# Later flips and respaced normalization steps in a second decoder layer, and the last stage's first batch begun inside that layer

**Trace summary.** One profiled execution on the slowest core, in us unless ns is written; L12 is line 12 of the kernel. 1 busy time (PEld: TensorE's weight loads), 2 busy tenths in 40 slices (PEclk: granted clock), 3 DMA queues, 4 the chain that ended last, 5 costly groups with the idle time before them and its releaser, 6 DMA issues.

```text
span 591.5 us, 10548 instructions
## 1 busy us (share of the span) xinstructions
PE 498.6 (84%) x3348; PEld 359.9 (61%) x3348; DVE 301.0 (51%) x873; ACT 289.6 (49%) x947; POOL 207.4 (35%) x384
## 2 busy tenths in 40 slices
PE   4999889999999998898886659798687788689993
PEld 4765454777877675745845547576565556456662
DVE  1334334656656765311317648646656633367882
ACT  1545445667766743254153428655555634223330
POOL 2000011324323543150062135546455645543543
PEclk9799999999999999779995658866967857879997
DMA  8900000000000000021412000000000000000000
GB/s 316 374 5 1 1 2 0 2 2 1 2 1 1 2 2 1 1 73 42 130 54 101 21 0 3 1 0 1 3 0 1 2 1 1 0 1 10 9 6 12
DMA packets 12210, 17.55 MB, mean 30 GB/s; under 512 B 897, under 2 KB 9729, under 8 KB 11777
## 3 DMA queue, kind: packets, MB, share of 16 engines
q1 hardware_dynamic: 11650, 15.89, 7.8%
q0 software_dynamic: 512, 1.05, 0.6%
HBM read 14.58 MB, written 2.36 MB: 29 GB/s over the span
## 4 chain that ended last, share of the span: by engine, by line
PE 59%; DVE 12%; ACT 10%; issue 9%; POOL 7%; DMA 1%; DVEq 0%; POOLq 0%; SPq 0%; ACTq 0%
PE bank L455 50%; PE bank L525 6%; ACT probs L819 5%; ACT k_a L865 2%; DVE negmax L958 2%; POOL rstd L1328 1%; POOL z L1341 1%; DMA attn_sb<-attn 1%; PE bank L639 1%; ACT mixt_x L834 1%; POOL ve L1327 1%; DVE r_sum L1255 1%; POOL z L1400 1%; POOL r L1338 1%; PE bank L614 1%
## 5 line engine op out<-in xcount | busy, mean ns | idle before, releaser
L819 ACT ACTIVATE probs<-bank,negmax 128x128 f32<-128x128 f32 (+2 forms) x512 | 136.6, 359 | 71.2 <-DVE negmax L958 71.0
L958 DVE TENSOR_REDUCE negmax<-bank 128x4 f32<-128x512 f32 (+2 forms) x128 | 73.4, 580 | 60.3 <-PE bank L455 60.0
L1365 POOL TENSOR_TENSOR probs<-probs,xinv 128x308 f32<-128x308 f32 (+1 forms) x64 | 45.0, 705 | 110.8 <-DVE xinv L974 110.8
L525 PE MATMUL bank<-const_sb,probs 128*128 128x128 f32 (+2 forms) x384 | 66.2, 299 | 11.4 <-POOL probs L1365 10.6
L455 PE MATMUL bank<-xt_a,attn_sb 128*128 128x128 f32 x384 | 62.2, 320 | 7.7 <-ACT xt_a L852 3.8
L455 PEld LDWEIGHTS bank<-xt_a,attn_sb 128*128 128x128 f32 x384 | 58.2, 233 | 11.6 <-issue 5.2
L525 PEld LDWEIGHTS bank<-const_sb,probs 128*128 128x128 f32 (+2 forms) x384 | 44.6, 143 | 32.3 <-POOL probs L1365 13.5
L826 ACT COPY probs_t<-bank 128x512 f32<-128x512 f32 (+1 forms) x64 | 37.8, 590 | 47.1 <-PE bank L525 47.0
L455 PE MATMUL bank<-g_x,xt_x 128*128 128x308 f32 (+1 forms) x128 | 54.1, 509 | 1.6 <-ACT xt_x L856 1.3
L455 PE MATMUL bank<-probs_t,v_x 77*64 77x128 f32 (+1 forms) x512 | 46.5, 308 | 4.3 <-DVE probs_t L965 1.6
L455 PE MATMUL bank<-ctx_all,ffn_sb 128*128 128x308 f32 x128 | 44.4, 466 | 6.8 <-ACT k_a L865 2.1
(11 more groups left out here) (184 smaller groups left out, 743.1 us busy)
## 6 DMA issues: line engine op xcount, KB each, us to landing
cross_sb<-cross SPq DMA_DIRECT2D x2, 2113.5 KB, 13.7
w_sb<-w SPq DMA_DIRECT2D x16, 256.0 KB, 4.9
ffn_sb<-ffn SPq DMA_DIRECT2D x1, 1672.0 KB, 7.0
attn_sb<-attn SPq DMA_DIRECT2D x2, 512.0 KB, 5.7
attn_sb<-attn SPq DMA_DIRECT2D x1, 772.0 KB, 17.9
slots_dram<-hidden SPq DMA_DIRECT2D x1, 640.0 KB, 18.7
outs_dram<-slot_out SPq DMA_DIRECT2D x2, 320.0 KB, 3.7
out<-cur_x SPq DMA_DIRECT2D x8, 64.0 KB, 1.5
```

Of the source, the lines that this page charges most:

```text
L525: last = nc.tensor.transpose(banks[u.turn % len(banks)][0:keys, i * P:(i + 1) * P], probs[:, u.ring, i, 0:keys], ident)
L819: last = nc.scalar.activation(probs[:, u.ring, i, 0:keys], scores[:, i, :], ACT.Exp, bias=negmax[:, u.ring, i:i + 1])
L958: nc.vector.tensor_reduce(negmax[:, u.ring, :], scores_of(layer, u), axis=AX_X, op=ALU.max, negate=True)\
L1365: gp.tensor_tensor(part, part, xinv[:, u.ring, :].unsqueeze(2).to_broadcast([P, GROUP, keys_of(layer, u)]), ALU.mult)\
```

**Old kernel.**

| | before |
|---|---|
| time, median of 3 runs | 585.85 us (584.05 to 590.93) |
| the profiled execution's own time, and its span | 593.29 us, 591.5 us |
| PE busy | 498.6 us, 84% |
| DVE busy | 301.0 us, 51% |
| ACT busy | 289.6 us, 49% |
| POOL busy | 207.4 us, 35% |
| chain that ended last, by engine | PE 59%, DVE 12%, ACT 10%, issue 9%, POOL 7% |

**Task.**

```python
x = _layernorm(x + _L0_attn_ref(x, ...))            # 16 heads
x = _layernorm(x + _L0_xattn_ref(x, ctx_1024, ...)) # 16 heads of 64 over the context
x = _layernorm(x + _L0_ffn_ref(x, ...))             # 8 experts, capacity
x = _layernorm(x + _L1_attn_ref(x, ...))
x = _layernorm(x + _L1_xattn_ref(x, ctx_1024, ...)) # stable norm on the way in and out, a null key
x = _layernorm(x + _L1_ffn_ref(x, ...))             # 16 experts of 64 and a shared one, top 2

def stable_layernorm(x, g):
    x = x / jax.lax.stop_gradient(jnp.max(x, axis=-1, keepdims=True))
    mean = jnp.mean(x, axis=-1, keepdims=True)
    var = jnp.mean(jnp.square(x - mean), axis=-1, keepdims=True)
    return (x - mean) * jax.lax.rsqrt(var + EPS) * g

def _moe(x, gate_w, w_gate, w_up, w_down, ws_gate, ws_up, ws_down):
    shared = jax.nn.silu(x @ ws_gate) * (x @ ws_up) @ ws_down
    scores = jax.nn.sigmoid(x @ gate_w.T)
    topk_w, topk_idx = jax.lax.top_k(scores, TOP_K)
    ...
    g = jnp.einsum('th,ehm->etm', x, w_gate)
    u = jnp.einsum('th,ehm->etm', x, w_up)
    eo = jnp.einsum('etm,emh->eth', jax.nn.silu(g) * u, w_down)
    return jnp.einsum('te,eth->th', route, eo) + shared
```

**Change tried.** In the second layer four things move, and the arithmetic stays. (1) Units of batches 1 to 4 that are flipped are flipped and valued one slot later; the probabilities' four places are given out by who gives one up first rather than in turn. (2) For batches 3 to 6 the steps from `ya` to `norm_a` are spaced by one or two slots more, and `xx` may come later; for batches 1 to 4 `yx` and `sz` come a slot later and `sx` and `norm_x` two; for batch 4 `after_x` and `norm_x` come later still. (3) The last batch's `ta`, `ya`, `after_a`, `sa` and `norm_a` come two to three slots earlier. (4) The last stage's first tile is taken before the layer's last norms, and its transpose, gate and up projections go into the slots 65, 66 and 67 on PE (bank 2 holds its transpose and gates), with the gates' copy on VectorE in slot 66; the second tile is taken in slot 67, ahead of the last batch's `after_x`.

The diff, cut to its core; each `u.ring` of the probabilities, their sums and inverses becomes `u.place` elsewhere too:

```diff
+LATER = range(1, 5)
...
+            u.later = int(layer == 1 and u.batch in LATER)
+            slots[u.nth + FLIP_LAG + u.later].flipped = u
+            slots[u.nth + VALUE_LAG + u.later].valued = u
     lay_scores(layer, units, slots)
+    lay_probs(units)
     return units, slots
+def lay_probs(units):
+    last = {i: None for i in range(RING)}
+    def given_up(i):
+        u = last[i]
+        return -1 if u is None else u.nth + (FLIP_LAG + u.later if u.turn is not None else 1)
+    for u in units:
+        u.place = min(last, key=given_up)
+        u.over = last[u.place]
+        last[u.place] = u
...
             out = last + 3
+            wide, final = 3 <= k < BATCHES - 1, k == BATCHES - 1
+            if final:
+                out = last + 1
             put(jobs, out, "ta", k)
-            put(jobs, out + 1, "ya", k)
-            put(pool, out + 2, "after_a", k)
-            put(stats, out + (3 if k < BATCHES - 1 else 2), "sa", k)
-            put(pool, out + (4 if k < BATCHES - 1 else 2), "norm_a", k)
-        put(jobs, min(out + 5, slot_of(layer, "x", k, 0) - 1), "xx", k)
+            put(jobs, out + (2 if wide else 1), "ya", k)
+            put(pool, out + (3 if wide else 1 if final else 2), "after_a", k)
+            put(stats, out + (5 if wide else 2 if final else 3), "sa", k)
+            put(pool, out + (6 if wide else 2 if final else 4), "norm_a", k)
+        put(jobs, min(out + (8 if layer and wide else 5), slot_of(layer, "x", k, 0) - 1), "xx", k)
         end = slot_of(layer, "x", k, 3) + VALUE_LAG + 1
+        if layer and k in LATER:
+            end += 1
         put(jobs, end, "yx", k)
-        put(pool, end + 1, "after_x", k)
+        behind = int(layer == 1 and k == LATER[-1])
+        put(pool, end + 1 + 2 * behind, "after_x", k)
         if layer:
             put(stats, end, "sz", k)
             if k < BATCHES - 1:
-                put(stats, end + 2, "sx", k)
-                put(pool, end + 3, "norm_x", k)
+                space = 1 if k in LATER else 0
+                put(stats, end + 2 + space + 2 * behind, "sx", k)
+                put(pool, end + 3 + space + behind, "norm_x", k)
+    for row in jobs.values():
+        if layer:
+            row.sort(key=lambda what: what not in (("ta", BATCHES - 1), ("ya", BATCHES - 1)))
...
+FFN_TURN, FFN_GATE, FFN_UP = (len(UNITS[1]) + n for n in (1, 2, 3))
 PLANS = [plan(layer) for layer in range(2)]
+PLANS[1][2].setdefault(FFN_TURN - 3, []).append(("ffn_take", 0))
+PLANS[1][2].setdefault(FFN_UP, []).append(("ffn_take", 1))
...
+        first_ps = bank[2]
...
-            for slot in ALL_SLOTS[layer]:
+            for n, slot in enumerate(ALL_SLOTS[layer], -1):
+                if layer and n == FFN_TURN:
+                    pe.wait_ge(s["probs"], len(UNITS[1]))
+                    pe_ffn_turn(pe, 0, first_ps)
+                elif layer and n == FFN_GATE:
+                    pe.wait_ge(in_ffn, 16)
+                    pe_ffn_gate(pe, 0, first_ps)
+                    pe_ffn_up(pe, 0, 0)
...
+                if layer and n == FFN_UP:
+                    pe.wait_ge(f["gate_sb"], 1)
+                    pe.wait_ge(s["flip_out_s"], FLIPS[1][-1].side_nth + 1)
+                    pe_ffn_up(pe, 0, 1)
...
+        def pe_ffn_turn(pe, k, ps):
+            pe.wait_ge(f["cur"], k + 1)
+            if not static(k) or k > 0:
+                pe.wait_ge(f["gate_sb"], k)
+            nc.tensor.transpose(ps[:, 0:P], cur_a[:], ident).then_inc(f["turned"], 1)
+        def pe_ffn_gate(pe, k, ps):
+            pe.wait_ge(f["xt"], k + 1)
+            mm(ps[:, 0:E2], xt_f[:], cut(ffn_sb, F_COLS, "gate"))
+            mm(ps[:, E2:E2 + 2 * M2], xt_f[:], cut(ffn_sb, F_COLS, "ws")).then_inc(f["gate"], 1)
+        def pe_ffn_up(pe, k, c):
+            wg, wu = cut(ffn_sb, F_COLS, "wg"), cut(ffn_sb, F_COLS, "wu")
+            if not static(k) or k > 0:
+                pe.wait_ge(f["hid"], k * 2 - 1 + c)
+            mm(up_ps[c][0][:, :], xt_f[:], wg[:, c * BANK:(c + 1) * BANK])
+            mm(up_ps[c][1][:, :], xt_f[:], wu[:, c * BANK:(c + 1) * BANK]).then_inc(f["up0"] if c == 0 else f["up1"], 1)
         def pe_ffn(pe):
             pe.wait_ge(in_ffn, 16)
-            gate_w, ws = cut(ffn_sb, F_COLS, "gate"), cut(ffn_sb, F_COLS, "ws")
-            wg, wu, wd = (cut(ffn_sb, F_COLS, n) for n in ("wg", "wu", "wd"))
+            wd = cut(ffn_sb, F_COLS, "wd")
...
-            turn(0)
-            up(0)
             turn(1)
...
-            if u.nth >= RING and flips(layer, UNITS[layer][u.nth - RING]):
-                act.wait_ge(s["flipped"], UNITS[layer][u.nth - RING].turn + 1)
+            if u.over and flips(layer, u.over):
+                act.wait_ge(s["flipped"], u.over.turn + 1)
+            elif u.over:
+                act.wait_ge(s["summed_a"], u.over.own + 1)
             for i in range(GROUP):
-                last = nc.scalar.activation(probs[:, u.ring, i, 0:keys], scores[:, i, :], ACT.Exp, bias=negmax[:, u.ring, i:i + 1])
+                last = nc.scalar.activation(probs[:, u.place, i, 0:keys], scores[:, i, :], ACT.Exp, bias=negmax[:, u.ring, i:i + 1])
...
+                if layer and n == FFN_TURN:
+                    act_ffn_turn(act, 0, first_ps)
...
+        def act_ffn_turn(act, k, ps):
+            act.wait_ge(f["turned"], k + 1)
+            nc.scalar.copy(xt_f[:], ps[:, 0:P]).then_inc(f["xt"], 1)
...
+                if layer and slot is ALL_SLOTS[1][FFN_GATE + 1]:
+                    dve_ffn_gate(dve, 0, first_ps)
...
+        def dve_ffn_gate(dve, k, ps):
+            dve.wait_ge(f["gate"], k + 1)
+            nc.vector.tensor_copy(gate_sb[:], ps[:, 0:E2 + 2 * M2]).then_inc(f["gate_sb"], 1)
...
-                gates(k)
+                if not static(k) or k > 0:
+                    dve_ffn_gate(dve, k, job_ps[0])
...
                     elif name == "after_x":
-                        if layer and k == BATCHES - 1:
-                            gp_ffn_take(gp, 0)
                         gp_after_x(gp, layer, s, k)
+                    elif name == "ffn_take":
+                        gp_ffn_take(gp, k)
                     else:
                         gp_norm_x(gp, layer, s, k)
@@ -1435,7 +1501,6 @@
                 elif layer and slot is ALL_SLOTS[1][1]:
                     gp_rstd_group(gp, 2)
             if layer:
-                gp_ffn_take(gp, 1)
```

More of the change, by code:

```diff
@@ L82, in __init__ @@
         self.bank, self.before = None, None
+        self.place, self.over, self.later = None, None, 0
 class Job:
@@ L139, in unit_slots @@
             sides[u.side] += 1
-            slots[u.nth + FLIP_LAG].flipped = u
-            slots[u.nth + VALUE_LAG].valued = u
+            u.later = int(layer == 1 and u.batch in LATER)
+            slots[u.nth + FLIP_LAG + u.later].flipped = u
+            slots[u.nth + VALUE_LAG + u.later].valued = u
     lay_scores(layer, units, slots)
+    lay_probs(units)
     return units, slots
+def lay_probs(units):
[7 more added lines that the diff above has]
+        last[u.place] = u
 def lay_scores(layer, units, slots):
@@ L524, in pe_unit_flip @@
             for i in range(GROUP):
-                last = nc.tensor.transpose(banks[u.turn % len(banks)][0:keys, i * P:(i + 1) * P], probs[:, u.ring, i, 0:keys], ident)
+                last = nc.tensor.transpose(banks[u.turn % len(banks)][0:keys, i * P:(i + 1) * P], probs[:, u.place, i, 0:keys], ident)
             last.then_inc(s["flipped"], 1)
@@ L756, in pe_experts @@
                 pe_job(pe, 1, sig[1], j)
+        def pe_ffn_turn(pe, k, ps):
[13 more added lines that the diff above has]
+            mm(up_ps[c][1][:, :], xt_f[:], wu[:, c * BANK:(c + 1) * BANK]).then_inc(f["up0"] if c == 0 else f["up1"], 1)
         def pe_ffn(pe):
             pe.wait_ge(in_ffn, 16)
-            gate_w, ws = cut(ffn_sb, F_COLS, "gate"), cut(ffn_sb, F_COLS, "ws")
-            wg, wu, wd = (cut(ffn_sb, F_COLS, n) for n in ("wg", "wu", "wd"))
+            wd = cut(ffn_sb, F_COLS, "wd")
             def turn(k):
[L764 to L767, removed]
+                pe_ffn_turn(pe, k, job_ps[0])
             def up(k):
-                pe.wait_ge(f["xt"], k + 1)
-                mm(job_ps[0][:, 0:E2], xt_f[:], gate_w)
-                mm(job_ps[0][:, E2:E2 + 2 * M2], xt_f[:], ws).then_inc(f["gate"], 1)
+                pe_ffn_gate(pe, k, job_ps[0])
                 for c in range(2):
[L775 to L778, removed]
+                    pe_ffn_up(pe, k, c)
             def down(k):
@@ L918, in act_experts @@
                 act_job(act, 1, sig[1], j)
+        def act_ffn_turn(act, k, ps):
+            act.wait_ge(f["turned"], k + 1)
+            nc.scalar.copy(xt_f[:], ps[:, 0:P]).then_inc(f["xt"], 1)
         def act_ffn(act):
             def turn(k):
-                act.wait_ge(f["turned"], k + 1)
-                nc.scalar.copy(xt_f[:], job_ps[0][:, 0:P]).then_inc(f["xt"], 1)
+                act_ffn_turn(act, k, job_ps[0])
             def squash(k):
```

(13 more changed lines are left out.)

**Outcome.** Slower: a run takes 0.87% more time than it did.

| | before | after |
|---|---|---|
| time, median of 20 runs each | 588.2 us (584.05 to 591.27) | 593.25 us (589.28 to 599.90) |
| ratio after / before | | 1.0087, 95% interval 1.0064 to 1.0111 |
| the profiled execution's own time, and its span | 593.29 us, 591.5 us | 593.09 us, 591.3 us |

What follows compares the result with a forecast made beforehand. TensorE was taken to set the pace without always being fed. Gains of 5 + 3.5 + 1 = 9.5 us, less 1.5 us for the clock, left 8 us off 585.85: likeliest 577.8 us, range 570 to 586.

Steps and rivals of the forecast that it cites:

- TensorE's idle time is all that can be won: Where the change acts, TensorE sets the pace but is not always fed; with equal work, only its idle time can shrink.
- Later flips and wider spacing: At each batch's stall, TensorE's 1.94 us wait for scaled probabilities mostly goes: 1.3 us for four batches or so, about 5 us.
- The last batch's query input comes earlier: TensorE's 2.57 us wait there shrinks, as its norms precede batch 4's on GpSimd: 3.5 of 5.75 us idle won.
- The early first tile gains 1 us: Last stage's first batch: about 2.5 us of waits, less some 1.5 us by which the last cross-attention output is pushed back.
- The clock takes 1.5 us: Over the gains: a fuller TensorE may be granted a lower clock (0.66 against 0.75), so 1.5 us of 9.5 is lost.
- The way to the other side: Later flips and early expert work only move waits while the clock stays low: some 592 us; slower by over 1%, chance 0.09.

**Why the prediction was wrong.**

The forecast was 577.8 us, with a range of 570 to 586; the kernel before took 588.2 us and the changed one 593.25. Stretches are compared with a second profile of the kernel before (span 585.3 us). They are cut at units of the second layer, which has 64, each four heads of a batch; "the handover" is its slots 53 to 60, where batch 4's last steps and the last batch's meet.

The main cause of the slower time: the steps of the last batch and of batch 4 were moved so that their norms, chains of small dependent steps on GpSimd, met in an unfavourable order, and the scaling of the probabilities that TensorE needs next stood behind them. With only these moves made in the kernel before (and batch 6's steps spaced wider, as in the change), it became 2.0% slower (598.61 us, ratio 1.0203, 1.0147 to 1.026). The stretch from unit 22 to 60 grew from 105.48 to 113.11 us, and units 54 to 60 took 26.52 us instead of 18.08, against 26.50 us with the full change. With these moves taken out of the changed kernel and all others kept, units 54 to 60 took 18.11 us, and the time could not be told from that of before (ratio 1.0013, 0.9973 to 1.0054; the full change has 1.0087, 1.0064 to 1.0111).

Step by step:

- *TensorE's idle time is all that can be won, as its work is the same.* Right as a frame. From unit 22 to 60 its busy time was 84.83 us before and 85.65 us after, and its idle time rose from 20.65 to 26.15 us. The idle time simply went the other way.
- *Later flips and wider spacing take most of the stall of each batch, 5 us in all.* Wrong. Where I looked, the later flip no longer waits for its probabilities, but the next batch's input, which GpSimd copies behind the same norm, then ends the wait. In the second profile of before TensorE waits 2.22 us for the probabilities, and in after, at the same point of the same batch, 2.15 us for that copy:

```profile
428.82 0.63 PE L525 MATMUL bank<-const_sb,probs 128*78 128x128 f32 x4 [2.22 <-POOL probs L1365]
```

```profile
429.95 0.30 PE L649 MATMUL bank<-const_sb,cur_a 128*128 128x128 f32 x1 [2.15 <-POOL cur_a L1417]
```

  With the later flips of batches 1 to 3 and the wide steps of batches 3 to 5 kept but the moves around the handover put back, units 22 to 60 took 105.28 us against 105.48: a gain of 0.2 us, not 5. Even that came with a higher granted clock (0.81 against 0.75), and TensorE idled for 24.80 us instead of 20.65.
- *The last batch's query input comes earlier, 3.5 us.* Wrong in sign, and the step that decided: with the moves around the handover alone, units 22 to 60 took 7.6 us more. I took the wait of 2.57 us at that input for the thing to remove and counted on GpSimd's total staying the same. It did (59.73 us of busy time from unit 22 to 60 in both), but its order did not. It first stood idle 7.89 us for the last batch's statistics, the last 2.66 us of them with batch 4's ready behind, then ran both norms, and TensorE waited 2.52 and 1.90 us for scaled probabilities. The Trainium skill's page "PSUM — Partial Sum Buffer", section "Engine vs sequencer instructions", says that GpSimd's queue is strictly first in, first out. By that rule the trace agrees: batch 4's statistics (`mv_z`) were ready at 469.15 us, and their norm began at 478.60, behind the last batch's.
- *The same on TensorE.* The last batch's output transpose was put first in its slot and waited 2.40 us for its input (`mix_a`), until 463.95 us. The input of batch 4's cross-attention output behind it was ready at 462.42, some 1.5 us earlier, and its matmuls began only at 464.19. The same page of the Trainium skill says that matmuls start and complete in program order, and the trace agrees. With only the old order on TensorE back the median was 588.82 us (ratio 1.0035, 1.0004 to 1.0065).
- *The early first tile gains 1 us.* Wrong by its size, and the reason given for so little was the right one. With the tile alone made early, the stretch from the layer's last maximum to the end took 92.58 us against 92.42. The last cross-attention output reached VectorE 15.17 us behind that maximum (505.19 - 490.02) instead of 13.35 (506.23 - 492.88), 1.8 us later where I had said 1.5. I take it that this took back what the early gates and projections won. That 1.8 is so close to 1.5 is luck: TensorE began that output 3.5 us later (13.11 us behind the maximum instead of 9.61), and its 16 matmuls then took 1.95 us at a granted clock of 1.00 instead of 3.62 us at 0.54.
- *The clock takes 1.5 us.* It took nothing over the layer's body: the mean granted clock from unit 22 to 60 was 0.75 before and 0.76 after. In units 60 to 63 it took about 1.0 us (10.53 us at 0.78 against 9.51 us at 0.90). It weighs more between single profiles: from unit 63 to the end the first one of before took 98.54 us at 0.88 and the second 92.42 us at 0.92, of the same kernel.
- *The way to the other side*, waits only moved while the clock stays low, named nearly the measured time (592 us, measured 593.25 us), but as an unlikely one: the range ended at 586 us. The nearness is mostly luck. Its reasons were the later flips and the early expert work; the early work cost nothing by itself (92.58 against 92.42 us), the order of the norms around the handover is not among them, and the clock had about 1.0 us of the loss.

The step that failed was to price a move by the wait that it targets, and above all the term of 3.5 us for the last batch's query input, which left out the new order of the norms on GpSimd. In its place stood 8.4 us more in units 54 to 60, 6.3 us net over units 22 to 60. What else stands behind the same chain has to be priced too.

Left open is how the loss divides. Putting back the order on TensorE recovered 0.5% in the timed runs, about 3 us, but 0.7 us of the 8.4 us in its profile and another 1.1 us in the three units behind. With only the last batch's steps put back, the timed runs could not be told from before (ratio 1.0016, 0.9967 to 1.0066), while the one profile still showed 26.09 us for units 54 to 60; so batch 4's own share rests on a single profile. Open too is why the moves around the handover cost 2.0% alone and the full change 0.9%.

**What to carry to other kernels.**

Where several engines walk one plan of slots in order, a step moved ahead must have its input ready, or it holds everything behind it: look up when the input comes, and what else stands in that queue. Price a removed stall by the next release behind the same chain (here the copy of the next batch, 2.15 us in place of 2.22). And cut two traces at the same unit of work, not at the same time; check a difference of stretches that the change hardly touches against a second profile of the same kernel before it is believed.

**What the runs showed that I had not expected.**

In this kernel the granted clock of TensorE stayed at half speed through a stretch in which it was busy nearly all the time. In the first profile of before it was 0.66 over 450 to 465 us with 13.61 us busy, and in the second, in windows of 3 us:

```profile
453.00:456.00 3.00, 2.81 (x14) 1.68 (x14) 2.35 (x8) 2.26 (x10) 1.95 (x4) 0.50 0.00 0
456.00:459.00 3.00, 3.00 (x23) 2.71 (x22) 1.02 (x3) 0.79 (x4) 1.33 (x3) 0.50 0.00 0
459.00:462.00 3.00, 2.88 (x15) 1.43 (x13) 2.69 (x10) 2.87 (x11) 1.85 (x4) 0.59 0.00 0
462.00:465.00 3.00, 2.96 (x25) 2.57 (x27) 1.37 (x6) 1.90 (x6) 1.68 (x3) 1.00 0.00 0
```

0.50 is the lower of its two levels, 1.2 GHz, and 1.00 the upper, 2.4 GHz. Before the clock fell, TensorE had waited 1.92 us for scaled probabilities. A group of 16 matmuls for the cross-attention output took 3.64 us at 0.50 in after and 2.02 us at 1.00 in the second profile of before. Executions of one kernel differ in this: the part behind unit 63 took 98.54 us at a mean clock of 0.88 in the first profile of before and 92.42 us at 0.92 in the second.
